# Shared expert with float32 operands in one matmul per product, and one float32 copy of the transposed rows

### What does this kernel compute?

```python
h = _layernorm(x) * (1 + ca) + sa
x = x + ga * attention(h)                       # 16 heads of 64, causal
h = _layernorm(x) * (1 + cb) + sb
scores = softmax(h @ router_w.T + router_bias)
top, idx = top_k(scores, 4); top = top / max(sum(top), 1e-12)
routed = sum_j top[:, j] * (silu(h @ gate_w[idx_j].T) * (h @ up_w[idx_j].T)) @ down_w[idx_j].T
shared = silu(h @ sgate_w.T) * (h @ sup_w.T) @ sdown_w.T
out = x + gb * (routed + shared)
```

### Which lines change?

The transposed rows are kept once, in float32, instead of as a float32 tile of two batches and two float32r tiles of all rows. The router and the shared expert read that one tile. Each gate and up product of the shared expert is one float32 matmul. VectorE copies the three transposed weight slices in one operation instead of a cast, a copy and a subtraction.

```diff
--- before.py
+++ after.py
...
@@ -126,13 +126,13 @@
         attention(nc, sem, xs, mod, ident, mean, rstd, w_q, w_k, w_v, w_o, sorted_h, zeros_in)
         layernorm_stats(nc, sem, "ln2", xs, mean, rstd)
         h = sb("h2", [P, ALL, D])
-        ht_hi, ht_lo = sb("h2t_hi", [P, B * S], F32R), sb("h2t_lo", [P, B * S], F32R)
+        ht = sb("h2t", [P, B * S])
         weight, slot = sb("weight", [P, ALL, TOPK]), sb("slot", [P, ALL, TOPK], U32)
         pair_experts = sb("pair_experts", [1, PARTS * PART_BLOCKS // 2], U32)
         gate_up, down = sb("gate_up", [P, E, 2 * H]), sb("down", [P, E, D])
-        routing(nc, sem, xs, mod, ident, mean, rstd, h, ht_hi, ht_lo, weight, slot, pair_experts, gate_up, down,
+        routing(nc, sem, xs, mod, ident, mean, rstd, h, ht, weight, slot, pair_experts, gate_up, down,
                 router_w, router_bias, gate_w, up_w, down_w)
-        experts(nc, sem, xs, mod, ident, h, ht_hi, ht_lo, weight, slot, pair_experts, gate_up, down, sorted_h, sorted_y,
+        experts(nc, sem, xs, mod, ident, h, ht, weight, slot, pair_experts, gate_up, down, sorted_h, sorted_y,
                 sgate_w, sup_w, sdown_w, zeros_in, out_tok)
 
 
...
@@ -826,7 +826,6 @@
         def ps(name, shape):
             return ctx.enter_context(nc.psum_tensor(name, shape, F32))
 
-        ht = sb("ht", [P, 2, S])
         rw, rwt = sb("rw", [E, D]), sb("rwt", [P, E])
         bias = sb("bias", [P, E])
         logits, scores = sb("logits", [P, ALL, E]), sb("scores", [P, ALL, E])
...
@@ -848,8 +847,7 @@
         ps_r, ps_m = ps("ps_r", [P, TILES, E]), ps("ps_m", [P, BANK])
         rw_in, bias_in, rwt_full, rwt_done, ids_done, before_one = (
             sem("rw_in"), sem("bias_in"), sem("rwt_full"), sem("rwt_done"), sem("ids_done"), sem("before_one"))
-        h_ready, ht_full, ht_done, hi_done, lo_done = (
-            sem("h2_ready"), sem("h2t_full"), sem("h2t_done"), sem("h2t_hi_done"), sem("h2t_lo_done"))
+        h_ready, ht_full, ht_done = sem("h2_ready"), sem("h2t_full"), sem("h2t_done")
         logits_full, logits_done, steps, loop_steps = (
             sem("logits_full"), sem("logits_done"), sem("routing_steps"), sem("h2_steps"))
 
...
@@ -910,9 +908,7 @@
                     for i in range(2):
                         turn_weights(2 * b + i, i)
                     pe.wait_ge(h_ready, b + 1)
-                    pe.wait_ge(hi_done, b + 1)
                     pe.wait_ge(ht_done, b + 1)
-                    pe.wait_ge(lo_done, b + 1)
                     for t in range(TILES):
                         last = nc.tensor.transpose(ps_t[:, k, t * P:(t + 1) * P], h[:, b * TILES + t, :], ident[:])
                     last.then_inc(ht_full, 1)
...
@@ -920,16 +916,14 @@
                     pe.wait_ge(ht_done, b + 3)
                     pe.wait_ge(logits_done, b + 1)
                     for t in range(TILES):
-                        last = mm(ps_r[:, t, :], ht[:, k, t * P:(t + 1) * P], rwt[:], start=True, stop=True)
+                        last = mm(ps_r[:, t, :], ht[:, b * S + t * P:b * S + (t + 1) * P], rwt[:], start=True, stop=True)
                     last.then_inc(logits_full, 1)
 
                 pe.wait_ge(ids_done, 5)
                 pe.wait_ge(earlier_done, 1)
                 mm(ps_m[:, 0:PARTS * E].rearrange("p (g e) -> p g e", g=PARTS), ones[:], earlier[:, :, PT, :],
                    start=True, stop=True).then_inc(counts_full, 1)
-                pe.wait_ge(hi_done, B + 2)
                 pe.wait_ge(ht_done, B + 2)
-                pe.wait_ge(lo_done, B + 2)
                 for g in range(PARTS):
                     dst = ps_t[:, 0, g * PT * E:(g + 1) * PT * E].rearrange("p (t e) -> p t e", e=E)
                     mm(dst, ones[:], earlier[:, g, 0:PT, :], start=True, stop=False)
...
@@ -944,7 +938,6 @@
             @block.scalar
             def _(act):
                 act.sem_inc(ht_done, 2)
-                act.sem_inc(hi_done, 2)
                 act.sem_inc(wt_done, 2)
                 act.wait_ge(rwt_full, 1)
                 nc.scalar.copy(rwt[:], ps_m[:, 0:E]).then_inc(rwt_done, 1)
...
@@ -964,9 +957,7 @@
                         for i in range(2):
                             keep_weights(two * 4 + (2 * k + i))
                         act.wait_ge(ht_full, b + 1)
-                        act.wait_ge(logits_full, b + 1)
-                        nc.scalar.copy(ht[:, k, :], ps_t[:, k, :]).then_inc(ht_done, 1)
-                        nc.scalar.copy(ht_hi[:, bass.ds(b * S, S)], ps_t[:, k, :]).then_inc(hi_done, 1)
+                        nc.scalar.copy(ht[:, bass.ds(b * S, S)], ps_t[:, k, :]).then_inc(ht_done, 1)
                 act.wait_ge(shifted, 1)
                 nc.scalar.activation(scores[:], scores[:], ACT.Exp)
                 nc.scalar.activation(weight[:], weight[:], ACT.Exp).then_inc(exp_done, 1)
...
@@ -974,7 +965,6 @@
             @block.vector
             def _(dve):
                 dve.sem_inc(logits_done, 1)
-                dve.sem_inc(lo_done, 2)
 
                 def normalise(b):
 
...
@@ -994,9 +984,6 @@
                 def finish(b, k):
 
                     ts = bass.ds(b * TILES, TILES)
-                    dve.wait_ge(hi_done, b + 3)
-                    nc.vector.tensor_tensor(ht_lo[:, bass.ds(b * S, S)], ps_t[:, k, :], f32(ht_hi[:, bass.ds(b * S, S)]),
-                                            ALU.subtract).then_inc(lo_done, 1)
                     dve.wait_ge(logits_full, b + 2)
                     nc.vector.tensor_tensor(logits[:, ts, :], ps_r[:],
                                             bias[:].unsqueeze(1).to_broadcast([P, TILES, E]), ALU.add
...
@@ -1114,8 +1101,7 @@
 
         GATE, UP, DOWN = range(3)
         raw = sb("raw_s", [P, 2, 3, P])
-        w_hi, w_lo = sb("ew_hi", [P, 2, 2, P], F32R), sb("ew_lo", [P, 2, 2, P], F32R)
-        downt = sb("downt", [P, 2, P])
+        wt = sb("ewt", [P, 2, 3, P])
         y = sb("y", [P, ALL, D])
         rows, y_rows = sb("rows", [P, BUFS, QUAD, D]), sb("y_rows", [P, BUFS, QUAD, D])
         x_t, hid_b, hid_t = sb("x_t", [P, 2, 2, P]), sb("hid_b", [P, 2, 2, H]), sb("hid_t", [P, 2, 2, P])
...
@@ -1126,7 +1112,7 @@
         ps_a, ps_b, ps_c, ps_d = [ps(f"ps_{x}", [P, 2, BANK]) for x in "abcd"]
         ps_g, ps_u, ps_y, ps_w = ps_a, ps_b, ps_c, ps_d[:, 0, 0:3 * P].rearrange("p (w c) -> p w c", w=3)
         raw_in = [sem("raw_s_in0"), sem("raw_s_in1")]
-        wt_full, hi_done, wt_ready = sem("swt_full"), sem("ew_hi_done"), sem("wt_ready")
+        wt_full, wt_ready = sem("swt_full"), sem("wt_ready")
         g_full, u_full, silu_done, hid_done, y_full, y_added = (
             sem("g_full"), sem("u_full"), sem("silu_done2"), sem("hid_done"), sem("y_full"), sem("y_added"))
 
...
@@ -1218,16 +1204,14 @@
                     cs = slice(ch * BANK, (ch + 1) * BANK)
                     for w, dst, free, full in ((GATE, ps_g, silu_done, g_full), (UP, ps_u, hid_done, u_full)):
                         pe.wait_ge(free, n * CHUNKS + ch + 1)
-                        mm(dst[:, k, :], w_hi[:, par, w, :], ht_hi[:, cs], start=True, stop=False)
-                        mm(dst[:, k, :], w_hi[:, par, w, :], ht_lo[:, cs], start=False, stop=False)
-                        mm(dst[:, k, :], w_lo[:, par, w, :], ht_hi[:, cs], start=False, stop=True).then_inc(full, 1)
+                        mm(dst[:, k, :], wt[:, par, w, :], ht[:, cs], start=True, stop=True).then_inc(full, 1)
 
                 def shared_down(n, par, ch):
                     k = ch % 2
                     pe.wait_ge(hid_done, n * CHUNKS + ch + 3)
                     pe.wait_ge(y_added, n * CHUNKS + ch + 1)
                     for t in range(CT):
-                        last = mm(ps_y[:, k, t * P:(t + 1) * P], hid[:, k, t * P:(t + 1) * P], downt[:, par, :],
+                        last = mm(ps_y[:, k, t * P:(t + 1) * P], hid[:, k, t * P:(t + 1) * P], wt[:, par, DOWN, :],
                                   start=True, stop=True)
                     last.then_inc(y_full, 1)
 
...
@@ -1349,11 +1333,7 @@
 
                 def prepare(n, par):
                     dve.wait_ge(wt_full, n + 3)
-                    nc.vector.tensor_copy(w_hi[:, par, :, :], ps_w[:, 0:2, :]).then_inc(hi_done, 1)
-                    nc.vector.tensor_copy(downt[:, par, :], ps_w[:, DOWN, :])
-                    dve.wait_ge(hi_done, n + 1)
-                    nc.vector.tensor_tensor(w_lo[:, par, :, :], ps_w[:, 0:2, :], f32(w_hi[:, par, :, :]), ALU.subtract
-                                            ).then_inc(wt_ready, 1)
+                    nc.vector.tensor_copy(wt[:, par], ps_w[:]).then_inc(wt_ready, 1)
 
                 def gate(n, ch):
                     k = ch % 2
```

(4 more changed lines are left out.)

### Where does the old version spend its time?

One profiled execution on the slowest core, in us unless ns is written; L12 is line 12 of the kernel. 1 busy time (PEld: TensorE's weight loads), 2 busy tenths in 40 slices (PEclk: granted clock), 3 DMA queues, 4 the chain that ended last, 5 costly groups with the idle time before them and its releaser, 6 DMA issues. The chain is left out here.

```text
span 1832.5 us, 33654 instructions
## 1 busy us (share of the span) xinstructions
PE 1546.3 (84%) x9069; PEld 1063.1 (58%) x9071; DVE 1184.9 (65%) x2633; ACT 898.2 (49%) x2080; POOL 741.8 (40%) x1008
## 2 busy tenths in 40 slices
PE   2799999999999999999999999999945399989800
PEld 1566666665666666566666666666623387766600
DVE  5666666667666666766667666666666665666853
ACT  2665666565666656566666656666634131111100
POOL 0433433333343443334344333433300377727475
PEclk6899999999999999999999999999977699999955
DMA  3600000000000000000000000000022114646432
GB/s 100 276 1 1 0 0 0 1 2 3 1 0 0 0 1 1 3 1 0 0 0 1 2 1 1 0 0 0 1 68 71 34 58 127 184 133 174 139 80 58
DMA packets 86665, 69.64 MB, mean 38 GB/s; under 512 B 7552, under 2 KB 78752, under 8 KB 86560
## 3 DMA queue, kind: packets, MB, share of 16 engines
q1 hardware_dynamic: 78080, 50.64, 8.9%
q0 software_dynamic: 8192, 16.79, 3.3%
q10 hardware_dynamic: 288, 0.92, 0.1%
HBM read 32.67 MB, written 35.65 MB: 37 GB/s over the span
## 5 line engine op out<-in xcount | busy, mean ns | idle before, releaser
L387 POOL TENSOR_SCALAR probs<-probs,row_inv 128x512 f32<-128x512 f32 (+7 forms) x512 | 391.1, 764 | 765.3 <-DVE row_inv L725 753.7
L647 ACT ACTIVATE probs<-ps_s,neg_max 128x512 f32<-128x512 f32 (+7 forms) x512 | 381.4, 745 | 322.9 <-DVE neg_max L737 317.7
L737 DVE TENSOR_REDUCE neg_max<-ps_s 128x1 f32<-128x512 f32 (+7 forms) x512 | 386.5, 755 | 184.0 <-PE ps_s L445 175.9
L457 PE MATMUL ps_pt<-ident,probs 128*128 128x128 f32 x2304 | 343.1, 276 | 6.0 <-ACT pt L588 5.6
L442 PE MATMUL ps_s<-k_st,q_hi 128*128 128x512 f32 (+2 forms) x768 | 312.8, 407 | 26.9 <-ACT probs L647 14.2
L457 PEld LDWEIGHTS ps_pt<-ident,probs 128*128 128x128 f32 x2304 | 268.9, 141 | 91.0 <-issue 36.2
L445 PE MATMUL ps_s<-k_st,q_lo 128*128 128x512 f32 (+2 forms) x768 | 309.1, 403 | 0.0
L474 PE MATMUL ps_o<-pt,v_two 128*64 128x512 f32 (+3 forms) x1536 | 289.9, 498 | 0.0
L588 DVE COPY pt<-ps_pt 128x128 f32<-128x128 f32 (+3 forms) x384 | 185.1, 482 | 84.7 <-PE ps_pt L457 78.9
L588 ACT COPY pt<-ps_pt 128x512 f32<-128x512 f32 (+3 forms) x384 | 203.5, 530 | 44.1 <-PE ps_pt L457 44.1
L442 PEld LDWEIGHTS ps_s<-k_st,q_hi 128*128 128x128 f32 x768 | 145.2, 189 | 124.2 <-issue 63.5
(11 more groups left out here) (214 smaller groups left out, 2253.2 us busy)
## 6 DMA issues: line engine op xcount, KB each, us to landing
sorted_h<-zeros SPq DMA_DIRECT2D x24, 512.0 KB, 5.5
rows<-sorted_h SPq DMA_DIRECT2D x48, 256.0 KB, 3.3
sorted_y<-y_rows SPq DMA_DIRECT2D x48, 256.0 KB, 2.2
xs<-in_L_attn_x_BSE SPq DMA_DIRECT2D x4, 512.0 KB, 7.1
raw<-in_L_ffn_gate_w SPq DMA_DIRECT2D x8, 256.0 KB, 3.1
raw<-in_L_ffn_up_w SPq DMA_DIRECT2D x8, 256.0 KB, 3.7
raw<-in_L_ffn_down_w SPq DMA_DIRECT2D x8, 256.0 KB, 4.3
sorted_h<-h,slot POOLq DMA_INDIRECT x128, 2.2
```

Of the source, the lines that this page charges most:

```text
L387: nc.gpsimd.tensor_scalar(pr, pr, row_inv[:, k:k + 1], 1.0, ALU.mult, ALU.mult).then_inc(norm_done, 1)
L457: last = tr(ps_pt[e][:, k, :], probs[:, u % (LAG + 1), (k0 + k) * P:(k0 + k + 1) * P], ident[:])
L647: nc.scalar.activation(probs[:, k, 0:n], ps_s[:, i % 2, 0:n], ACT.Exp, bias=neg_max[:, k:k + 1], accum_out=row_sum[:, k:k + 1]).then_inc(e ...
L737: nc.vector.tensor_reduce(neg_max[:, k:k + 1], ps_s[:, i % 2, 0:n], AX.X, ALU.max, negate=True).then_inc(max_done, 1)
```

### What were the times without the change?

| what | value |
|---|---|
| median of 3 runs | 1837.18 us (1835.09 to 1838.13) |
| span of the profiled execution | 1832.5 us |
| its own time | not listed apart from the three runs |
| TensorE busy over the span | 84% |
| VectorE, ScalarE, GpSimd busy | 65%, 49%, 40% |
| first and last scatter of GpSimd begin (L1191) | 1446.54 and 1607.2 us |
| VectorE's work on the first shared weights (L1352, L1353, L1355) | 1450.44 to 1451.40 us |
| first shared matmul (L1221) begins | 1451.45 us |
| one batch in `routing`: ScalarE copy (L968), ScalarE cast (L969), VectorE subtraction (L998) | 1.01, 1.02, 1.23 us |
| the same batch: router matmuls (L923) end, subtraction ends, router sums (L1001) begin | 1393.73, 1393.71, 1393.76 us |

### What was expected?

It took the stage where TensorE and GpSimd run side by side to end with TensorE instead of the scatter: 10.6 - 0.5 - 3.1 = 7.0 us later, so 1837.2 + 7.0 - 1.8 = 1842.4 us, range 1838.6 to 1846.0.

### Faster or slower?

Run time stayed within half a per cent, up by 0.48%.

The changed kernel takes 1844.85 us (median of 4 runs, 1842.89 to 1846.28); the kernel before took 1836.45 us (median of 4, 1835.09 to 1838.13). The ratio is 1.0048, with a 95% interval of 1.0034 to 1.0063: 8.4 us slower. The prediction was 1842.4 us, with 1838.6 to 1846.0 as its range. The profiled execution took 1844.05 us and has a span of 1842.3 us.

A forecast was written before the change was run, and what follows sets the result against it.

The forecast's parts named there:

- A wide float32 product costs more than the three it replaces: Shared expert's gate and up products on TensorE: each grows by 0.165 us, times 64, 10.6 us in all.
- Routing and the first weights: Before the shared expert: one copy replaces three VectorE operations, first product about 0.5 us earlier; router's chain and scatters keep their times.
- The slack: Between the shared expert's last sum and the turned scattered rows: 3.1 us of TensorE's wait absorbs growth, after a short handover.
- The clock: At the routed experts' start: with about 1 us of idle TensorE stays at its upper level, giving back about 1.8 us.

### Why the time rose by 8.4 us, and where the prediction was off

**The main cause.** Each gate or up product of the shared expert was three float32r matmuls of 512 columns and became one float32 matmul of 512 columns. In the traces three float32r matmuls take 3 x 0.233 = 0.70 us of TensorE and the one float32 matmul takes 0.86 us. A chunk, two such products and the down products, grew from 2.28 to 2.61 us, and the whole shared expert, from its first product to its last sum, from 76.86 to 87.97 us. The routed experts cannot start before that sum. Before the change 3.24 us lay between that sum and the start of the routed experts, which waited for the scattered rows; that slack is used up, and the rest delays everything behind it. With one float32r product instead of the float32 one, and the rest of the change kept, the time was 1836.83 us beside 1836.05 before the change, a ratio of 1.0009 (0.9998 to 1.0019). With 7.9 us of float32r matmuls added to the unchanged kernel it was 1842.51 us, a ratio of 1.0032 (1.0021 to 1.0043). Both say that the length of this TensorE stage past its slack is what costs. The first leaves room for 3.5 us from the rest of the change, but the trace of the changed kernel finds no such cost: from routing's start on, every stretch but the shared expert is shorter than before.

**A wide float32 product costs more than the three it replaces.** This was the step that gave the sign, worked out from products of 256 columns elsewhere in the kernel, at 0.165 us more per product. Measured: (2.61 - 2.28) / 2 = 0.165 us. That it fits to the last digit is luck, since 0.165 was taken from between two readings, 0.14 and 0.18. Predicted 10.6 us for the stage, measured 11.1; the excess lies in the first products, which run at a granted clock of 0.50: from the first product to the first down product it was 5.78 us instead of 4.39, 1.4 us more for four products. The Trainium skill, "FP8 and Floating Point Precision", section "TensorE Precision Notes", says that true FP32 takes four passes through the array. This case comes near to it: 0.86 us against 0.233 for one float32r matmul of the same columns is a factor of 3.7. As an estimate from that page's four passes, 4 x 0.233 us would be 0.93 us and a growth of 0.23 us per product, more than the 0.165 measured. In the traces three matmuls became one that costs 3.7 of them, so the smaller count was more work.

**Routing and the first weights.** Predicted: the first product starts 0.5 us earlier and routing, which turns the rows and computes the slots, keeps its time. Measured: the first product starts 1.06 us earlier, counted from routing's start; VectorE's work on the first weights fell from 0.96 to 0.56 us, and the first scatter came 88.49 us after routing's start instead of 89.39. Two other kernels with the new routing (one float32r product, early register load) had 88.41 and 89.14 us there, one with the old routing (a fourth float32r product) had 89.59, so a gain of some tenths is likely and its size is not settled.

**The slack.** The prediction took 3.1 us of the 3.24 as free, because the handover from the last sum to the turned rows would be short. This term was mis-sized. TensorE also loads the first pair of expert numbers into a register there, and only the wait for rows had hidden it. With the wait gone the gap was 1.02 us, and only 2.22 us were free. The load itself took 0.50 us of it, a register operation and a bounds check behind it 0.17 and 0.03 us, and the rest lies in short gaps around them. With all that moved to the start of the stage the gap was 0.05 us. The Trainium skill, "DMA: Bandwidth & Descriptors", section "Latency and other measured facts", gives a floor of about 600 ns for a tensor_load. In this trace the first load took 0.50 us, the median of 96 took 0.304 and the shortest 0.297, with 0.79 for the longest, so the measurement stands against a floor of that size here and decides.

**The clock.** The prediction said that with about 1 us of idle TensorE would stay at its upper level, and gave back 1.8 us for it, an estimate that rests on a mean clock of 0.83 over 20 us and shows no further working. This step failed. TensorE was idle for 1.74 us, since the last sum runs on VectorE (with its hand-over) before the register load, and the granted clock fell to 0.50 at 1543.0 us, after TensorE had already restarted at 1542.13. It was low for 3.4 us of work instead of 5.1. The stretch from the first turned rows to the third gate-and-up pair of the routed experts gave back 0.55 us (5.70 to 5.15), not 1.8. With the register load moved ahead the idle was 0.78 us, the clock stayed at 1.00, and that stretch took 4.24 us, in the one execution that was traced. So 1.46 of the forecast 1.8 us were there to be had, but only behind a shorter idle.

**The sum.** Predicted 10.6 - 0.5 - 3.1 - 1.8 = 5.2 us. Measured from routing's start to the end of the span in the two profiled executions: 11.1 - 1.1 - 2.2 - 0.55 - 0.2 = 7.05 us, the last term being all that follows the third pair. The two mis-sized terms, slack (0.9) and clock (1.3), account for more than the difference between 5.2 and 7.05. The medians differ by 8.4 us, which leaves about 1.4 us that is not located; a fourth float32r product in the unchanged kernel leaves a like rest, 5.1 us located and 6.5 by the medians. Ahead of routing, in code that none of these changes touches, the five profiled executions differ by up to 2.75 us (1357.15 to 1359.90), so the rest can lie there. Most of that goes with the clock: over the same 7256 matmuls TensorE was busy for 1245.8 and 1245.9 us in the two that reached routing first (the kernel before and the early register load), with a mean granted clock of 0.98, and for 1247.6 to 1248.0 us in the other three, with 0.97. Why the clock was low for longer in those was not tried. The saving from the earlier register load, 1.9 us at the restart of one trace, shows only as 0.6 us in the medians and inside their intervals.

The growth was thus forecast 3.2 us too small. The time came out only 2.45 us off because the forecast started from 1837.2 us, where the median before is 1836.45 with a fourth run; that part is luck.

### What carries over to other kernels?

Count TensorE work in columns times the measured time of its type, not in matmuls, and take the price of a wide product from a narrower one of the same type in the same trace. When an engine runs beside another one, the slack between them is not the whole wait: look for what the wait hides in that engine's own queue (a register load and what hangs on it here, 1.0 us) and for what its idle time does to the clock. The first microseconds of a stage's growth may be free (2.2 of 11.1 us here); the rest is paid.

### What did the runs show of the hardware?

- TensorE's granted clock fell to 0.50 at 1543.0 us, 0.9 us after the engine had started again at 1542.13 from an idle of 1.74 us. A clock that is still up when the engine restarts can thus fall afterwards. With a fourth float32r product in the unchanged kernel the idle was 2.02 us and the clock fell about 0.4 us behind the restart at 1540.17 (a mean of 0.64 from 1540 to 1542). In the one trace with an idle of 0.78 us in the same place no fall followed.
- At the upper clock, 2.4 GHz, one float32 matmul of 512 columns took 0.86 us from start to start and one float32r matmul of 512 columns 0.233 us.
- One register load from SBUF took 0.30 us in the median of 96 on TensorE's queue and 0.79 us at most. The first, with its register operation and bounds check, kept the engine from work for about 1.0 us.
